# Three GpSimd instructions of each attention chunk moved to VectorE, the value weight's addition issued one chunk earlier

## The edit

The additions `below` and `above` and the `y_remainder` of chunks 0 to 6 are taken from GpSimd's program and put into VectorE's: `below` behind `refine` of the chunk before, `y_remainder` behind the product into `ee`, `above` behind the value scan. GpSimd issues the value weight's addition after the output weight's addition of chunk 5 instead of chunk 6. Counters that one engine now increments alone are merged (`b_done` into `s_scan`, `a_done` into `sv_scan`, `t_done` into `d_done`, `rd_done` into `y_done`) and the waits renumbered; the declarations of the counters are left out here.

```diff
@@ -726,7 +726,7 @@
 
                 act.wait_ge(proj["k"], c + 1)
                 if c > 0:
-                    act.wait_ge(b_done, c)
+                    act.wait_ge(s_scan, 2 * c)
                     act.wait_ge(euv_done, c)
                 else:
                     act.wait_ge(g_proj, KC)
@@ -749,22 +749,22 @@
             def exp_r(c):
                 act.wait_ge(proj["r"], c + 1)
                 if c > 0:
-                    act.wait_ge(d_done, c)
+                    act.wait_ge(d_done, 2 * c)
                 sc.activation(er[:, :, :], seqs(ring_bank(attn_group("r", c))), ACT.Exp, bias=nbr[:, c:c + 1],
                               scale=-MIX["r"]).then_inc(r_exp, 1)
 
             def reciprocal(c):
 
-                act.wait_ge(d_done, c + 1)
+                act.wait_ge(d_done, 2 * c + 2)
                 act.wait_ge(consts_set, 3)
                 if c > 0:
-                    act.wait_ge(y_done, c)
+                    act.wait_ge(y_done, 3 * c)
                 sc.activation(rc[:, :, :], ss[c % 2][:, :, 0:T], ACT.Ln, scale=2.0 ** -LN_SHIFT).then_inc(rc_done, 1)
                 act.wait_ge(rc_done, 2 * c + 1)
                 sc.activation(rc[:, :, :], rc[:, :, :], ACT.Exp, scale=-1.0, bias=shift[:, 0:1]).then_inc(rc_done, 1)
 
             def y_split(c):
-                act.wait_ge(y_done, c + 1)
+                act.wait_ge(y_done, 3 * c + 3)
                 if c >= 2:
                     act.wait_ge(wo_done, c - 1)
                 high(y_hi[c % 2][:, :], flat(yy), y_high)
@@ -1038,15 +1038,30 @@
                                         scalar=negw[:, c:c + 1], in1=seqs(ring_bank(attn_group("k", c))),
                                         op0=ALU.mult, op1=ALU.add).then_inc(arg_done, 1)
 
+            def below(c):
+                dve.wait_ge(eu_clip, c + 1)
+                dve.wait_ge(s_scan, 2 * c + 1)
+                s = ss[c % 2][:, :, 0:T]
+                ve.tensor_tensor(s, s, eu[:, :, :], ALU.add).then_inc(s_scan, 1)
+
+            def above(c):
+                dve.wait_ge(euv_done, c + 1)
+                dve.wait_ge(sv_scan, 2 * c + 1)
+                ve.tensor_tensor(sv[:, :, 0:T], sv[:, :, 0:T], euv[:, :, :], ALU.add).then_inc(sv_scan, 1)
+
+            def y_remainder(c):
+                dve.wait_ge(y_high, c + 1)
+                rest(y_lo[c % 2][:, :], flat(yy), y_hi[c % 2][:, :], y_rest)
+
             def quotient(c):
                 dve.wait_ge(rc_done, 2 * c + 2)
-                dve.wait_ge(a_done, c + 1)
-                ve.tensor_tensor(sv[:, :, 0:T], rc[:, :, :], sv[:, :, 0:T], ALU.mult).then_inc(rd_done, 1)
-                ve.tensor_tensor(rc[:, :, :], rc[:, :, :], ss[c % 2][:, :, 0:T], ALU.mult).then_inc(rd_done, 1)
+                dve.wait_ge(sv_scan, 2 * c + 2)
+                ve.tensor_tensor(sv[:, :, 0:T], rc[:, :, :], sv[:, :, 0:T], ALU.mult).then_inc(y_done, 1)
+                ve.tensor_tensor(rc[:, :, :], rc[:, :, :], ss[c % 2][:, :, 0:T], ALU.mult).then_inc(y_done, 1)
 
             def refine(c):
 
-                dve.wait_ge(rd_done, 2 * c + 2)
+                dve.wait_ge(y_done, 3 * c + 2)
                 if c > 0:
                     dve.wait_ge(y_rest, c)
                 ve.scalar_tensor_tensor(out=yy[:, :, :], in0=rc[:, :, :], scalar=2.0, in1=sv[:, :, 0:T],
@@ -1063,17 +1078,21 @@
                 if c > 0:
                     quotient(c - 1)
                     refine(c - 1)
+                below(c)
                 dve.wait_ge(v_left, c + 1)
                 dve.wait_ge(eu_clip, c + 1)
                 if c > 0:
-                    dve.wait_ge(a_done, c)
+                    dve.wait_ge(sv_scan, 2 * c)
                 ve.tensor_tensor(euv[:, :, :], vv[:, :, :], eu[:, :, :], ALU.mult).then_inc(euv_done, 1)
-                dve.wait_ge(s_scan, c + 1)
+                dve.wait_ge(s_scan, 2 * c + 1)
                 ve.tensor_tensor(ee[:, :, 1:], vv[:, :, :], ee[:, :, 1:], ALU.mult).then_inc(ev_done, 1)
+                if c > 0:
+                    y_remainder(c - 1)
                 dve.wait_ge(ev_done, c + 1)
                 ve.tensor_tensor_scan(flat(sv), mask[:, :], flat(ee), 0.0, ALU.mult, ALU.add).then_inc(sv_scan, 1)
+                above(c)
                 dve.wait_ge(r_exp, c + 1)
-                ve.tensor_scalar(er[:, :, :], er[:, :, :], 1.0, SIG_CAP, ALU.add, ALU.min).then_inc(t_done, 1)
+                ve.tensor_scalar(er[:, :, :], er[:, :, :], 1.0, SIG_CAP, ALU.add, ALU.min).then_inc(d_done, 1)
 
                 if c == 0:
                     bias_rest(0)
@@ -1081,8 +1100,8 @@
                         query_bias_rest(k)
                 elif c == BQ_CHUNK:
                     bias_side()
-                dve.wait_ge(t_done, c + 1)
-                dve.wait_ge(b_done, c + 1)
+                dve.wait_ge(d_done, 2 * c + 1)
+                dve.wait_ge(s_scan, 2 * c + 2)
                 d = ss[c % 2][:, :, 0:T]
                 ve.tensor_tensor(d, er[:, :, :], d, ALU.mult).then_inc(d_done, 1)
 
@@ -1101,11 +1120,6 @@
             def residual1(s):
                 dve.wait_ge(sums_done, s + 1)
                 ve.tensor_tensor(x_sb[:, s, :], x_sb[:, s, :], acc[s][:, :], ALU.subtract).then_inc(res1, 1)
-
-            def y_remainder():
-
-                dve.wait_ge(y_high, HC)
-                rest(y_lo[(HC - 1) % 2][:, :], flat(yy), y_hi[(HC - 1) % 2][:, :], y_rest)
 
             def vo_remainder(j):
                 dve.wait_ge(vo_high, j + 1)
@@ -1250,7 +1264,7 @@
             refine(HC - 1)
             val_remainder(0)
             val_remainder(1)
-            y_remainder()
+            y_remainder(HC - 1)
             bias_rest(1)
             add_and_measure(1, 0)
             add_and_measure(1, 1)
@@ -1360,21 +1374,6 @@
                 pool.wait_ge(mix_high, n + 1)
                 rest(mix_lo[m][:, k, :], mixtmp[:, n % 4, :], mix_hi[m][:, k, :], mixrest_p)
 
-            def y_remainder(c):
-                pool.wait_ge(y_high, c + 1)
-                rest(y_lo[c % 2][:, :], flat(yy), y_hi[c % 2][:, :], y_rest)
-
-            def below(c):
-                pool.wait_ge(eu_clip, c + 1)
-                pool.wait_ge(s_scan, c + 1)
-                s = ss[c % 2][:, :, 0:T]
-                gp.tensor_tensor(s, s, eu[:, :, :], ALU.add).then_inc(b_done, 1)
-
-            def above(c):
-                pool.wait_ge(euv_done, c + 1)
-                pool.wait_ge(sv_scan, c + 1)
-                gp.tensor_tensor(sv[:, :, 0:T], sv[:, :, 0:T], euv[:, :, :], ALU.add).then_inc(a_done, 1)
-
             def value_weight_add():
                 pool.wait_ge(vw_neg, KC)
                 gp.dma_start(wvx_lo[:, :, :], a["xwv_t"], accum_op=ALU.add).then_inc(wv_rest, 16)
@@ -1431,16 +1430,13 @@
             mix_rest(2 * KC + 2)
             kvr_add(1)
             for c in range(HC):
-                below(c)
                 if c > 0:
-                    y_remainder(c - 1)
                     if c + 2 < HC:
                         kvr_add(c + 2)
-                above(c)
                 if c == 0:
                     kvr_add(2)
                 o_add(c)
-                if c == 6:
+                if c == 5:
                     value_weight_add()
             output_weight_add()
             rstd_of(1, 0, 1)
```

More of the change, by code:

```diff
@@ L196, in decoder @@
             sem(n) for n in ("eu_exp", "e_exp", "r_exp", "v_left", "rc_done", "y_high"))
[L197 to L200, removed]
+        arg_done, eu_clip, e_clip, s_scan, euv_done, ev_done, sv_scan, d_done, y_done = (
+            sem(n) for n in ("arg_done", "eu_clip", "e_clip", "s_scan", "euv_done", "ev_done", "sv_scan",
+                             "d_done", "y_done"))
+        y_rest = sem("y_rest")
         xt2_high, xt2_rest, sc_done, sc_left, mx_done, nb_done, exp_done, pt_done, pt_high, pt_rest = (
```

## The program it belongs to

```python
R = (_time_interp(x, EPS_R) @ Wr.T + br)
K = (_time_interp(x, EPS_K) @ Wk.T + bk)
V = (_time_interp(x, EPS_V) @ Wv.T + bv)
e = jnp.exp(jnp.clip(W + K, -20.0, 10.0))
past_attention = jnp.cumsum(e * V, axis=1)
past_energy = jnp.cumsum(e, axis=1)
eu = jnp.exp(jnp.clip(U.reshape(1, 1, H, HS) + K, -20.0, 10.0))
A = shift(past_attention) + eu * V
B = shift(past_energy) + eu
out = (jax.nn.sigmoid(R) * (A / B)).reshape(n, t, -1) @ Wo.T + bo
```

## Baseline

| what | value |
|---|---|
| median of 3 runs (range) | 240.99 us (239.44 to 241.69) |
| profiled execution, its time | 238.36 us |
| profiled execution, its span (core 7, the slowest) | 236.5 us |
| spans of the 8 cores | 227.6 to 236.5 us |
| busy: TensorE / VectorE / ScalarE / GpSimd | 206.5 / 186.9 / 141.3 / 98.5 us |
| core 7, 120 to 132 us: TensorE / VectorE / ScalarE / GpSimd busy, granted clock | 12.00 / 10.86 / 9.37 / 5.91 us, 1.00 |
| core 1, 120 to 132 us: the same | 12.00 / 10.47 / 9.04 / 5.52 us, 0.81 |
| GpSimd's additions to `ss` and `sv`, rest of y, mean of one | 1.573, 1.305, 1.608 us |
| core 7, VectorE: energy scan `ss`, product with `er` beside GpSimd's addition | 1.23, 1.67 us |
| core 2, TensorE's wait for the value weight's addition | 0.48 us |
| the value weight's addition on core 7: issued, time to landing | at 139.47 us, 11.5 us |

### Profiler output for the unedited kernel

The page is one execution under the profiler, slowest core; times in us unless marked ns, Lnnn a source line. Parts: engine busy times, 40 slices in busy tenths (PEclk is TensorE's granted clock), DMA queues, the critical chain, the costliest instruction groups (busy, mean ns, idle before and its releaser), DMA issues.

```text
span 236.5 us, 2815 instructions; the slowest of 8 cores (227.6 to 236.5 us)
## 1 busy us (share of the span) xinstructions
PE 206.5 (87%) x935; PEld 169.0 (71%) x935; DVE 186.9 (79%) x263; ACT 141.3 (60%) x255; POOL 98.5 (42%) x97
## 2 busy tenths in 40 slices
PE   5773999671999999999999993499999999989994
PEld 3552987540787888888878882388787988879884
DVE  1266999986679999989898999737974869886975
ACT  3232777655686767686868676237495455337550
POOL 0054955780326464636454455501330232824500
PEclk9798699999598898899899999599999999999999
DMA  4798960008864989993878509991099509000103
GB/s 75 208 283 174 304 239 0 3 0 205 327 116 101 236 189 281 265 182 56 254 148 179 129 9 237 344 191 22 0 212 212 114 0 177 0 0 3 44 0 137
DMA packets 11022, 33.44 MB, mean 141 GB/s; under 512 B 1536, under 2 KB 2816, under 8 KB 9728
## 3 DMA queue, kind: packets, MB, share of 16 engines
q0 software_dynamic: 2880, 12.85, 29.2%
q1 hardware_dynamic: 8128, 20.42, 28.2%
HBM read 32.21 MB, written 1.05 MB: 141 GB/s over the span
## 4 chain that ended last, share of the span: by engine, by line
PE 29%; DVE 26%; ACT 16%; DMA 12%; issue 8%; SPq 5%; POOL 2%; DVEq 0%; ACTq 0%; POOLq 0%
PE bank L393 8%; PE bank L394 8%; PE bank L395 8%; DMA wvx_lo<-in_xwv_t 5%; DVE rc L1045 4%; DMA mu_sb<-in_mu 4%; DVE mixtmp L1000 4%; DMA ring_raw<-in_w_kvr 3%; ACT ring_lo L691 3%; DVE sv L1074 2%; ACT ee L739 2%; DVE ee L1037 2%; DVE sv L1044 2%; SPq L303 2%; PE bank L449 2%
## 5 line engine op out<-in xcount | busy, mean ns | idle before, releaser
L1371 POOL TENSOR_TENSOR ss<-ss,eu 128x512 f32<-128x512 f32 x8 | 12.6, 1573 | 29.5 <-DVE ss L1062 29.5
L393 PE MATMUL bank<-mix_k_hi,ring_hi 128*128 128x512 f32 x32 | 14.2, 443 | 6.1 <-DMA ring_lo<-in_w_kvr 5.2
L691 ACT ACTIVATE ring_lo<-ring_raw 128x512 fp32r<-128x512 f32 x29 | 17.9, 618 | 0.0
L1334 POOL TENSOR_TENSOR y_lo<-yy,y_hi 128x512 fp32r<-128x512 f32 x7 | 11.3, 1608 | 14.1 <-ACT y_hi L677 14.1
L1074 DVE TENSOR_TENSOR_SCAN sv<-mask,ee 128x514 f32<-128x514 f32 x8 | 16.6, 2078 | 0.3
L1000 DVE SCALAR_TENSOR_TENSOR mixtmp<-xtp 128x512 f32<-128x512 f32 x12 | 16.4, 1396 | 0.4 <-ACT xtp L683 0.3
L704 ACT ACTIVATE ring_hi<-ring_raw 128x512 fp32r<-128x512 f32 x21 | 13.0, 618 | 3.9 <-DMA ring_raw<-in_w_kvr 3.9
L393 PE MATMUL bank<-mix_r_hi,ring_hi 128*128 128x512 f32 x32 | 13.2, 411 | 1.8 <-issue 1.6
L393 PE MATMUL bank<-mix_v_hi,ring_hi 128*128 128x512 f32 x32 | 13.2, 413 | 1.3 <-issue 1.3
L1354 POOL TENSOR_TENSOR rstd<-mv,eps 128x1 f32<-128x1 f32 (+1 forms) x10 | 2.8, 282 | 26.5 <-DVE mv L978 25.6
L394 PE MATMUL bank<-mix_k_lo,ring_hi 128*128 128x512 f32 x32 | 13.7, 427 | 0.0
(11 more groups left out here) (209 smaller groups left out, 715.5 us busy)
## 6 DMA issues: line engine op xcount, KB each, us to landing
ring_raw<-in_w_kvr SPq DMA_DIRECT2D x7, 768.0 KB, 8.0
ring_lo<-in_w_kvr POOLq DMA_DIRECT2D x7, 768.0 KB, 8.4
ring_raw<-in_wo_t SPq DMA_DIRECT2D x8, 256.0 KB, 4.4
ring_lo<-in_wo_t POOLq DMA_DIRECT2D x8, 256.0 KB, 7.3
ctx_raw<-in_ctx_t SPq DMA_DIRECT2D x4, 256.0 KB, 9.6
x_sb<-in_x SPq DMA_DIRECT2D x2, 512.0 KB, 9.2
wqx_raw<-in_xwq SPq DMA_DIRECT2D x4, 256.0 KB, 9.8
wvx_raw<-in_xwv_t SPq DMA_DIRECT2D x1, 1024.0 KB, 8.4
```

Source lines behind the costliest of these rows:

```text
L393: te.matmul(dst, ah, bh, start=first, stop=False)
L691: sc.activation(dst, src, ACT.Copy, scale=-1.0).then_inc(done, 1)
L1334: gp.tensor_tensor(dst, src, rounded(hi), ALU.subtract).then_inc(done, 1)
L1371: gp.tensor_tensor(s, s, eu[:, :, :], ALU.add).then_inc(b_done, 1)
```

## Forecast, written ahead of the run

The prediction took the chunk loop as bound by TensorE and, beside it, VectorE. The slowest core falls from 236.5 to about 234.7 us, 1.8 less, taken as 2.2: 240.99 - 2.2 = 238.8 us, range 235.5 to 241.5.

## On the chip

Run time went down by 5.9%.

The changed kernel took 227.95 us (median of 4 runs, 225.17 to 230.23), the kernel before 240.22 us (median of 4, 239.25 to 241.69). The ratio is 0.9406, with a 95% interval from 0.929 to 0.952. The forecast was 238.8 us and a range that ended at 235.5.

What follows compares the result with a forecast made beforehand.

Steps and rivals of the forecast that it cites:

- VectorE's gain of roughly 1 us a chunk: Chunk loop: VectorE gets back about 3.1 us, adds three instructions under 0.7 us each, gaining roughly 1 us a chunk.
- That this gain lies off the path: In the chunk loop TensorE, busy in all 12.00 us of the windows, has no gap to give.
- The reading of VectorE's load beside it: In the windows between 60 and 144 us, VectorE was busy for 10.9 to 11.4 of 12 us beside TensorE.
- The early issue as the certain gain: The value weight's addition, issued after chunk 5, lands near 139 us, before TensorE ends the projections at 144.2 us.
- Its size: On core 7, 6.8 us of waiting removed and some of the slow start behind it (0.80 us for the first product).
- That cores 1 and 2 would hold the end: Waiting only 0.57 and 0.48 us, they lose about 1 us each from 235.4 and 235.8; slowest lands near 234.7.
- The way to the other side: On slow cores added instructions cost 0.5 us more over eight chunks: 244 us (slower by over 1%: 0.07).

Runs made afterwards that it cites:

- the last group: Runs on one chip against the kernel before (242.91 us): it again 242.18, whole change 228.86, early issue alone 235.42 us, moves alone without an interval.

## Afterwards

### Why the prediction was wrong

The main cause of the measured 5.9% is that VectorE's chain and GpSimd's queue, not TensorE, decided when the products behind the chunks could run. Moving the three instructions of each chunk from GpSimd to VectorE ends VectorE's last y 6.8 us earlier and frees the queue in which the transfer that completes the value weight stood. The first residual behind the attention came 14.4 us earlier with the whole change (109.2 to 94.8 us after the first chunk began, median of the cores at full clock), 13.7 us earlier with the three moves alone and 6.9 us earlier with the early issue alone; the 74 us behind it did not change, or grew to 75.6 us with the early issue alone. How much of the 13.7 us belongs to VectorE's shorter chunks and how much to the freed queue is not shown: the kernel that would tell them apart, the whole change with VectorE's chunks lengthened by two more instructions, ran only with the grant low (0.989 of the kernel before).

- VectorE's gain of roughly 1 us a chunk, from an end to the collisions with GpSimd: right. The chunks went from 11.9 to 11.1 us, 0.8 us, and the contended product from 1.79 to 0.68 us.
- That this gain lies off the path, since TensorE has no gap in the loop: this step failed. In the loop TensorE had little to give, though not nothing (at full clock its last projection began 2.5 us earlier, as its waits for weights issued by GpSimd shrank), but behind the loop it waited for VectorE's last y. With the early issue alone the ratio was 0.971 and TensorE waited there for 4.4 to 5.4 us by core; with the whole change the ratio was 0.944 and the wait at most 1.3 us. The reading of VectorE's load beside it, 10.9 to 11.4 of 12 us from 60 to 144 us, holds from 72 us on only; from 60 to 72 us it was busy for 8.6 us.
- The early issue as the certain gain: the wait was real, 7.4 to 11.8 us by core at full clock, and the early issue alone removed it. But the moves remove it without that edit. With the moves alone and the issue left in chunk 6, the addition left 10.9 us earlier, TensorE waited 0.2 us for it on one core and on no other, and two runs took 225.68 and 227.0 us, as the whole change does (226.63 to 229.8 us in four of its five runs beside them). That is no interval, though the traces of the eight cores of one such run agree. What the early issue adds to the moves, 0.7 us by the first residual, is not told from nothing by the times.
- Its size: the wait was booked as 6.8 us and "some" of the slow start. On core 1 at full clock it was 11.8 us, and products then ran at a granted clock of 0.50 for about 3.9 us, which cost about 1.9 us more.
- That cores 1 and 2 would hold the end, with waits of 0.57 and 0.48 us: this was the step that set the number 238.8. They waited so little because in the one profiled execution they had been granted 0.81 in the chunks (120 to 132 us), and so reached the value products late. A clock of one execution was taken for a property of the cores. At full clock the kernel before took 242.9 and 241.2 us in two comparisons, no less than the 237.1 us it took with the grant low: TensorE only waited longer. The whole change gave 0.944 and 0.953 there. After the change cores 1 and 2 took 224.3 and 218.6 us, where about 1 us less than 235.4 and 235.8 us had been forecast.
- The way to the other side, that the added instructions cost more than the collisions gave back: it did not happen, at 0.6 us from start to start each.

Did the change raise the clock? Not in the chunks. With the three instructions off GpSimd it was 0.81 in the chunks of four cores on one occasion (from 84 us on), and the kernel before was granted 1.00 in them on another (from 108 us on, all cores). The means over a whole execution did rise at full clock, from about 0.95 to 0.97. On one core the windows show where: from 135 to 160 us, around the wait and the restart at 0.50, the grant was 0.61 and 0.86 before and 1.00 after. That is a consequence of the removed wait and not its cause. With the low grant, the early issue alone took 0.987 of the kernel before, and the whole change with one of the three instructions put back 0.991. What the whole change is worth there was not measured. TensorE was idle for almost none of the time from 84 to 135 us in the kernels traced there, so well under 5% is our estimate.

### What to carry to other kernels

A queue that issues transfers should not also hold elementwise instructions that wait for a busy engine: look at what stands ahead of the issue in its program, not only at where the issue is written. Two waits that end close together must be priced together, for removing one is worth only the distance to the next: here the early issue alone gave 6.9 us, and the whole 14.4 us, read from milestones of the traces set side by side. Before giving the gain to one of two edits, look whether the other edit removes the same wait. And before a core is called bound by TensorE, ask what it would wait for if its clock were full: one execution's clock is not a property of the core.

### What the runs showed of the hardware that was not expected

The granted clock in the chunks is neither the kernel's nor the chip's. On a chip with the same number the kernel before had means of 0.88 to 0.94 by core in one group and mostly 0.94 to 0.96 in another, and took 237.11 us in the first and 242.91 us in the second. The level that the windows show is 0.81. The Trainium skill, page "TensorE: Matmul & The Clock Gate", section "Seeing it yourself", states a peak-current limiter that takes a whole die to 13/16 of the clock under dense products on several of its cores. The level agrees (0.81). The traces differ on when it comes: with the whole change, in the execution of 227.65 us, TensorE was busy for 21.9 to 22.0 of the 22 us from 108 to 130 us on all 8 cores, at a grant of 1.00. They differ on the die too: in the last group single runs show one pair of neighbouring cores low while the others are not, such as 0.854 and 0.855 on cores 2 and 3 beside 0.949 and 0.949 on cores 0 and 1. Why the grant differed between the groups stays open.
